# Two of 128 gathered row columns are fetched row by row from SyncE's queue

### What is the reference?

```python
    kv_scores, indices = _pk(x, Wq_pk, pk_keys)                # 128 tokens x 8 heads x 16 picks
    ind = indices + offsets[None, None, :, None]
    k = jnp.einsum('bnhk,bnhkd->bnhd', kv_scores, keys_table[ind])
    v = jnp.einsum('bnhk,bnhkd->bnhd', kv_scores, values_table[ind])
...
    x = x + _L0_gnn_ref(_layernorm(x), adj, ...)
    x = x + _L0_ffn_ref(_layernorm(x), ...)                    # the memory layer above
    x = x + _L1_gnn_ref(_layernorm(x), adj, ...)
    x = x + _L1_ffn_ref(_layernorm(x), ...)
```

### Which lines change?

The last two columns of each graph's last group (the last of the carried ones) are no longer gathered by GpSimd. TensorE transposes their indices at the start of the turn, VectorE copies them as whole numbers into `row_idx`, and SyncE, once that copy and the carried sums are done, reads them into registers 32 at a time and issues a DMA of one row for each of 128 tokens, twice. The rows land in a buffer of their own, which TensorE reads in the next turn; SyncE waits for them at the end of its turn.

```diff
@@ -72,6 +72,8 @@
 FOLD_KEYS, FOLD = 6, 14
 FINAL, FINAL_SLOTS = 36, 5
 VECTOR_HEADS = (0, 2)
+BY_ROW = 2
+LOAD = 32
 
 
 PARAMS = [
@@ -115,6 +117,7 @@
 SIGNALS = """
 cols_in keys_in load_done const_done fold_row fold_mm fold_keys fold_out
 vector_steps scalar_steps
+row_ps row_idx row_in
 early_idx hand_idx hand_w hand_h2T hand_kv
 a_x_in a_adj_in a_var a_rstd a_h a_hT_ps a_hTa a_scores a_alpha a_p a_pT_ps a_pT a_o a_h2
 a_h2T_ps a_h2T a_sim_ps a_sims a_wdiff a_wexp
@@ -185,6 +188,8 @@
     m.idx_a = sb("idx_a", [128, HEADS * TOPK], U32)
     m.idx_g = sb("idx_g", [128, HEADS * TOPK], U32)
     m.idx_l = sb("idx_l", [128, CARRIED * GROUP], U32)
+    m.row_idx = sb("row_idx", [BY_ROW, 128], U32)
+    m.rows = sb("rows", [128, BY_ROW, ROW])
     m.w_a = sb("w_a", [128, HEADS * TOPK])
     m.w_g = sb("w_g", [128, HEADS * TOPK])
     m.kv_g = sb("kv_g", [128, HEADS, ROW])
@@ -349,8 +354,10 @@
     def gathered_by(graph, n):
 
 
-        per_turn = HEADS * GROUPS // RING
-        return (graph * per_turn + n // RING + 1) * (16 * GROUP)
+        short = BY_ROW if n % RING == RING - 1 else 0
+        per_turn = HEADS * TOPK // RING - short
+        so_far = (n // RING + 1) * GROUP - (short if n == HEADS * GROUPS - 1 else 0)
+        return (graph * per_turn + so_far) * 16
 
 
     c_at = {(9 * k) // 4: k for k in range(26)}
@@ -368,16 +375,37 @@
                 sp.dma_start(m.factors[:, KEY_COLS:], dram["factors"][:, KEY_COLS:]).then_inc(s["load_done"], 16)
             if do_c:
                 sp.dma_start(m.cadj[:, :], dram["adj"][c]).then_inc(s["c_adj_in"], 16)
+
+            def fetch_rows(column, part):
+
+                tokens = slice(part * LOAD, (part + 1) * LOAD)
+                _, found = nc.values_load_multi_w_load_instructions(
+                    m.row_idx[column:column + 1, tokens], engines=[mybir.EngineType.SP],
+                    min_val=0, max_val=HEADS * NK_HEAD - 1, skip_runtime_bounds_check_because="two key numbers and a head number")
+                for j, at in enumerate(found):
+                    token = part * LOAD + j
+                    sp.dma_start(m.rows[token:token + 1, column, :], dram["table"][bass.ds(at, 1), :])\
+                        .then_inc(s["row_in"], 16)
+
+            if do_g:
+                sp.wait_ge(s["row_idx"], 1)
+                if do_c:
+                    sp.wait_ge(s["g_carried"], CARRIED)
+                for column in range(BY_ROW):
+                    for part in range(128 // LOAD):
+                        fetch_rows(column, part)
             if do_d:
                 sp.wait_ge(s["d_out"], 1)
                 sp.dma_start(dram["out"][d], m.dout[:, :]).then_inc(s["d_stored"], 16)
                 sp.wait_ge(s["d_stored"], 16)
+            if do_g:
+                sp.wait_ge(s["row_in"], 16 * 128 * BY_ROW)
 
         @block.gpsimd
         def _(pool):
             def gather(n, columns):
 
-                for k in range(GROUP):
+                for k in range(GROUP - (BY_ROW if n == HEADS * GROUPS - 1 else 0)):
                     pool.indirect_dma_start(
                         out=m.ring[:, n % RING, k, :], out_offset=None, in_=dram["table"],
                         in_offset=bass.IndirectOffsetOnAxis(ap=columns[:, k:k + 1], axis=0),
@@ -444,8 +472,10 @@
             def sum_group(h, r, n):
 
                 for k in range(GROUP):
+                    at = k - (GROUP - BY_ROW)
+                    by_row = n == HEADS * GROUPS - 1 and at >= 0
                     last = pe.matmul(m.G0[:, 0:ROW], m.diag[:, groups_before(h, r) % DIAGS, k, :],
-                                     m.ring[:, n % RING, k, :],
+                                     m.rows[:, at, :] if by_row else m.ring[:, n % RING, k, :],
                                      start=(r == 0 and k == 0), stop=(r == GROUPS - 1 and k == GROUP - 1))
                 return last
 
@@ -656,6 +686,9 @@
                                          start=(q == 0), stop=(q == KC - 1))
                     last.then_inc(s["d_f_ps"], 1)
 
+            if do_g:
+                transpose(m.A0[0:BY_ROW, 0:128], m.chosen[:, HEADS - 1, TOPK - BY_ROW:], 128)\
+                    .then_inc(s["row_ps"], 1)
             if do_c:
 
                 for n in range(IN_TURN, HEADS * GROUPS):
@@ -1272,6 +1305,9 @@
                 dve.wait_ge(s["hand_h2T"], 1)
             if do_g:
                 step(dve.tensor_copy(m.hand_g[:, :, :], m.hand_a[:, :, :]))
+            if do_g:
+                dve.wait_ge(s["row_ps"], 1)
+                dve.tensor_copy(m.row_idx[:, :], m.A0[0:BY_ROW, 0:128]).then_inc(s["row_idx"], 1)
             for slot in range(SLOTS):
                 if do_a:
                     stage_a(slot)
```

### What did one profiled run look like?

One profiled execution on the slowest core, in us unless ns is written; L12 is line 12 of the kernel. 1 busy time (PEld: TensorE's weight loads), 2 busy tenths in 40 slices (PEclk: granted clock), 3 DMA queues, 4 the chain that ended last, 5 costly groups with the idle time before them and its releaser, 6 DMA issues. The chain is left out here.

```text
span 10619.1 us, 139592 instructions
## 1 busy us (share of the span) xinstructions
PE 7402.7 (70%) x35648; PEld 5560.8 (52%) x35648; DVE 6622.2 (62%) x37390; ACT 4738.7 (45%) x14413; POOL 7898.2 (74%) x8211
## 2 busy tenths in 40 slices
PE   4666766777677677666677676777766766767767
PEld 3555555555555555555555555555555555555555
DVE  6666666666666666666566666666666666666652
ACT  2444444444444444444444444444444444444443
POOL 5777777777777777777777777777777777777773
PEclk7878888788888878888887888888888888887877
DMA  3333333333333333333333333333333333333331
GB/s 110 105 105 106 104 106 106 104 106 105 105 106 105 105 105 104 106 106 105 106 105 105 106 104 106 105 105 106 105 105 106 105 105 105 104 106 105 104 105 46
DMA packets 430997, 1102.53 MB, mean 104 GB/s; under 512 B 135360, under 2 KB 168128, under 8 KB 430336
## 3 DMA queue, kind: packets, MB, share of 16 engines
q0 software_dynamic: 393216, 1074.27, 34.7%
q1 hardware_dynamic: 37312, 24.28, 0.8%
HBM read 1093.81 MB, written 4.19 MB: 103 GB/s over the span
## 5 line engine op out<-in xcount | busy, mean ns | idle before, releaser
L381 POOL DMA_INDIRECT ring<-table,idx_g x7656 | 7386.2, 965 | 2348.0 <-issue 2289.1
L447 PE MATMUL G<-ring,diag 128*128 128x256 f32 x12288 | 4038.6, 486 | 2514.7 <-DMA ring<-table,idx_g 2150.0
L447 PEld LDWEIGHTS G<-ring,diag 128*128 128x128 f32 x12288 | 2807.2, 239 | 3471.4 <-DMA ring<-table,idx_g 2590.3
L759 ACT ACTIVATE diag<-ident,w_g 128x128 f32<-128x128 f32 x6144 | 1949.4, 391 | 1544.7 <-PE G L447 1542.4
L1053 DVE SCALAR_TENSOR_TENSOR junk<-iota,posf,ci 128x54 f32<-128x54 f32 x7680 | 1564.1, 271 | 11.3
L1088 DVE SCALAR_TENSOR_TENSOR kv_g<-ring,w_g,kv_g 128x256 f32<-128x256 f32 x1920 | 928.3, 484 | 198.3 <-DMA ring<-table,idx_g 142.1
L1266 DVE COPY idx_g<-idx_a 128x128 uint32<-128x128 uint32 x64 | 15.9, 248 | 1064.1 <-issue 1018.8
L1053 DVE DVE_READ_ACCUMULATOR junk<-iota,posf,ci 128x1 f32 x7680 | 614.1, 80 | 0.0
L381 POOL DMA_INDIRECT ring<-table,idx_l x512 | 483.8, 945 | 155.9 <-issue 133.1
L970 DVE FIND_INDEX8 topi<-top,sims 128x8 uint32<-128x128 f32 x2048 | 557.6, 284 | 0.0
L775 ACT ACTIVATE catt<-catt,cnm 128x128 f32<-128x128 f32 x1024 | 395.8, 387 | 319.5 <-DVE cnm L1133 173.3
(11 more groups left out here) (252 smaller groups left out, 11140.4 us busy)
## 6 DMA issues: line engine op xcount, KB each, us to landing
ring<-table,idx_g POOLq DMA_INDIRECT x7656
ring<-table,idx_l POOLq DMA_INDIRECT x512
params_sb<-params SPq DMA_DIRECT2D x1, 6010.0 KB, 17.6
ax<-x SPq DMA_DIRECT2D x64, 64.0 KB
aadj<-adj SPq DMA_DIRECT2D x64, 64.0 KB, 2.5
cadj<-adj SPq DMA_DIRECT2D x64, 64.0 KB
out<-dres SPq DMA_DIRECT2D x64, 64.0 KB
ring<-factors SPq DMA_DIRECT2D x1, 1024.0 KB, 7.8
```

The source lines that it names most:

```text
L381: pool.indirect_dma_start(out=m.ring[:, n % RING, k, :], out_offset=None, in_=dram["table"], in_offset=bass.IndirectOffsetOnAxis(ap=column ...
L447: last = pe.matmul(m.G0[:, 0:ROW], m.diag[:, groups_before(h, r) % DIAGS, k, :], m.ring[:, n % RING, k, :], start=(r == 0 and k == 0), sto ...
L759: last = act.activation(m.diag[:, before % DIAGS, k, :], m.ident[:, :], ACT.Copy, scale=m.w_g[:, at:at + 1])
```

### How fast was the old version?

| | |
|---|---|
| time, median of 3 runs | 10644.01 us (10642.91 to 10645.81) |
| the profiled execution's own span | 10619.1 us |
| busy: PE, DVE, ACT, POOL | 7402.7 (70%), 6622.2 (62%), 4738.7 (45%), 7898.2 us (74%) |
| gathers, L381 | 7656 + 512, mean 965 and 945 ns |
| idle of POOL ahead of the 7656 gathers | 2348.0 us, of it 2289.1 us "issue" |
| a turn, by SyncE's first load at 5096.06 and 5257.10 us | 161.04 us |
| DMA, mean busy share of 16 engines, software queue | 34.7% |

### What was predicted before the run?

GpSimd's unpaused gathers, 128 of 1.25 us in a turn of 161 us, were taken to bound the kernel; 10644 - 22 = 10622 us, 8 times in 10 between 10585 and 10800.

### Faster or slower?

New time over old: 0.9943, so faster.

| | before | after |
|---|---|---|
| time, median, first comparison | 10643.46 us (10640.34 to 10645.81) | 10583.89 us (10578.36 to 10586.52) |
| ratio | | 0.9943, 95% interval 0.9929 to 0.9958 |
| time, median, second comparison | 10624.74 us (10615.82 to 10629.81) | 10550.19 us (10546.33 to 10558.82) |
| ratio | | 0.9928, 95% interval 0.9911 to 0.9944 |
| the profiled execution's own span | 10619.1 us | 10584.4 us |

The change makes the kernel 0.6 to 0.7% faster: 60 us in the first comparison, 75 us in the second. Between the two traces it is 34.7 us; the profiled execution of before (span 10619.1 us) was some 20 us quicker than all of that comparison's timed ones.

The account below looks back on a forecast made before the run.

Parts of the forecast that it names:

- the saving would be mostly lost in waiting for the index copy: At the turn's boundary: seven gather intervals, 8.75 us, against 9.98 us to the next graph's first gather; GpSimd idle for the rest.
- 125 forecast: SyncE's 256 fetches a turn: 125 us, begun some 8 us into the turn, done near 133 us, ahead of the barrier.
- some 10 us for reading registers: SyncE's queue: about 10 us a turn for register reads, part of the 125 us for its fetches.
- 0.45 us a fetch: SyncE's queue: pace assumed for 256 fetches; its register-addressed loads followed each other at 0.43 and 0.57 us.
- turns in which GpSimd already waited: Turn's boundary: in 37 turns the index copy already released the gather; those were to gain nothing.
- The strongest way to the slower side: SyncE at 0.60 us a row: fetches 154 us, turn about 166 us, 10950 us; slower by over 0.2% given 0.30.
- the sum's one saving: Turn's boundary: about 0.9 us from each of some 24 turns not yet waiting, 22 us in all.
- 1.27 us to give: Boundary of the turn read: nine gather intervals reach 11.25 us, the next graph's first gather could start after 9.98 us.

### Why the prediction got the side and missed the size

**The main cause.** Most of the saving is lost at the turn's boundary. Removing two of 128 gathers of 1.25 us frees 2.5 us a turn, 160 us over 64 graphs, but they were two of the eight gathers that GpSimd issues while the turn ends (the carried ones), and those hid a chain: rows land, TensorE sums the last group ahead of them, all engines meet, VectorE copies the next indices. From the start of the last gather ahead of those eight to the next graph's first gather, the changed kernel took 11.07 us on average in one trace and 10.79 us in another. Nine gather intervals (11.25 us) hid nearly all of that chain (11.50 us on average before), and seven (8.75 us) do not. GpSimd's idle time for the index copy, above its usual gap of 0.30 us, grew from 15.8 to 138.3 us. With the same two columns taken from the group just ahead of the carried ones, the kernel took 10469.70 us against 10626.58 us (ratio 0.985), the whole of the 2.5 us a turn.

**What held.** The prediction said that the saving would be mostly lost in waiting for the index copy, and not through SyncE. Both are shown: without the row fetches the gain was the same (ratio 0.9945), and the fetches alone changed nothing (ratio 1.0005). In the turn read, SyncE's 256 fetches took 121.8 us against 125 forecast, started 4.5 us behind its last other load, and were done 33 us ahead of the next turn's first load. The parts of the forecast were off against each other: it had some 10 us for reading registers, with no row behind it, where eight reads of 2.1 us took 17 us, and 0.45 us a fetch besides, where it was about 0.42 us. Right too was that turns in which GpSimd already waited would gain nothing. The strongest way to the slower side, 0.60 us a row, did not come: a row took 121.8 / 256 = 0.48 us with its share of the register reads.

**The step that failed.** It is the size of the sum's one saving: 0.9 us from each of some 24 turns that do not wait yet, 22 us in all, so 10622 us. No working stands behind the 0.9 us: the one turn read had 1.27 us to give. Measured were 10583.89 us, 60 us less than before and just below the range, and in a second comparison 75 us less. Three things were in its place:

- The gain of a turn is 1.16 us and not 0.9, and the number of turns that gain is not a constant. What decides is TensorE's granted clock while it sums the last group ahead of the carried ones: at 1.00 the sum takes 1.99 us and the chain in the changed kernel 10.08 us on average; with a slower clock the sum takes 3.0 to 3.8 us and the chain 11.88 us. Before, the two kinds took 11.24 and 11.67 us, since the gathers covered most of the difference. So a full-clock boundary gains 1.16 us and a slow one loses 0.21 us; it loses as much without the row fetches, and why stays open. There were 23 full-clock boundaries of 60 in the trace of before, 27 in one trace of the changed kernel and 36 in another, and the mean chain fell from 11.50 us to 11.07 and to 10.79 us: 26 and 43 us over 60 boundaries.
- The ends of the program gain too, and the sum had only the steady turns. At the two boundaries ahead of those 60 and the one behind them the chain took 8.79, 8.77 and 8.78 us instead of 11.23, 11.25 and 11.26: the whole 2.5 us each, 7.4 us. In the first trace the stretch up to the first of the 60 boundaries is 5.3 us shorter (the gather that ends it starts at 542.17 instead of 547.48 us), and the stretch behind the last one 8.6 us. With 20.8 us between them this is the traces' 34.7 us. In the second trace the two stretches are 4.2 and 1.8 us shorter, so the rest of these stretches varies from trace to trace.
- Of the first comparison's 60 us, 25 are not in the traces. The turn was read in one traced execution of before (span 10619.1 us), and the timed ones in that comparison were some 20 us longer (10640 to 10646 us). In two later comparisons they lay between 10614 and 10638 us. No trace has caught an execution near 10643 us, so what is longer in it stays open; so does why full-clock boundaries were more frequent in one trace than in another of the same kernel.

The Trainium skill, in "TensorE: Matmul & The Clock Gate", section "What's actually happening", names two levels, 1.2 and 2.4 GHz, between which the clock is gated. The trace agrees: the granted clock was 0.53 of full speed over a sum of 3.63 us and 1.00 over one of 1.99 us. The Trainium skill's page "Perfetto Trace Analysis", section "Summary: the profiler window per engine type", says that a GpSimd DMA's shown end is the end of descriptor generation, not of the data's movement. The trace agrees: a gather shown as ended at 5078.13 us let TensorE start at 5080.02 us, and those 1.9 us belong to the chain.

Two ranges given for experiments were too narrow. With four gathered columns fewer and no row fetches the kernel took 10550.83 us, 25 us less than with two fewer and no fetches in another comparison, where I had allowed 16. The changed kernel itself took 10550.19 us beside it, a ratio of 0.9928 where I had allowed 0.9940 to 0.9965. At this size, only ratios within one comparison can be trusted.

### What carries over to other kernels?

An engine that never pauses still has work of two kinds: that which sets the pace, and that which covers another chain at a loop's boundary. Before work is removed from it, measure that chain from its first cause to its release, and take away only work that does not cover it; here the same saving was worth 157 us one group earlier and 60 to 75 us where it was made. Once the cover is gone, whatever varies in the chain, here TensorE's clock, shows up in the time.

### What did the runs show of the hardware that was not expected?

- SyncE is a usable gatherer of single rows: reading 32 registers took 2.1 us (median 2122 ns), a register-addressed one-row DMA 0.22 us of its queue, and a row all told 0.48 us. GpSimd needs 1.25 us for 128 rows, so SyncE is about 49 times slower by the row, but it had the time, and the fetches alone changed nothing (ratio 1.0005).
- A one-row DMA of 1 KB made two packets: 32,768 more packets on the hardware queue and 16.84 MB for 16,384 rows, 1028 bytes a row.
- With 256 fetches in its program, SyncE came to its first load of a turn 4.33 us behind the end of TensorE's last sum (5087.98 against 5083.65 us), before about 2.0 us (5257.10 against 5255.11 us). Without the fetches it was 2.0 us again (5075.88 against 5073.88 us). The input then landed late enough that VectorE waited for it 53 times, 41.1 us in all, where before it had waited 3 times, 3.6 us. With the fetches alone added these waits were 53.7 us, and the time did not change.
